# Graph attention: the attention product one graph later, and the zero-row test shared by POOL and DVE

## The diff under test

The product with v, the output projection and the store move from step graph+3 to step graph+4 on all engines. The test for rows of zeros is split: POOL adds the two halves of each row of negated scores (64 + 64 elements, 12 heads), DVE takes the maximum magnitude of those sums, and a small DVE operation (`largest`) takes the maximum of that and "the row's extreme is not zero". The addition stands on POOL after the root of h's variance and before the addition of bo. POOL's multiplication of the mean by -1 goes, since h is now made with a subtraction; a combined semaphore of POOL becomes two.

```diff
-AHEAD = {"av": -3, "h_t": 4, "o": -3, "v": 2}
+AHEAD = {"av": -4, "h_t": 4, "o": -4, "v": 2}
...
+        half_sums = sb("half_sums", [HEADS, nodes // 2])
+        max_sum = sb("max_sum", [2, HEADS])
...
-                if there(s - 3):
-                    store(s - 3)
+                if there(s - 4):
+                    store(s - 4)
...
-                nc.gpsimd.tensor_tensor(minus_mean[:, place, :], mean_var[:, place, 0:1], minus_one[:],
-                                        ALU.mult).then_inc(s_small, 1)
...
-                                        minus_mean[:, graph % RING, :], rstd[:, graph % RING, :],
-                                        ALU.add, ALU.mult).then_inc(s_h, 1)
+                                        mean_var[:, graph % RING, 0:1], rstd[:, graph % RING, :],
+                                        ALU.subtract, ALU.mult).then_inc(s_h, 1)
+
+            def halve_rows(graph):
+
+                pool.wait_ge(s_biased, quads * (graph + 1))
+
+                wait(pool, s_abs, graph)
+                of = scores[:, graph % 2, :, :, :].rearrange("p t j m -> p (t j) m")
+                nc.gpsimd.tensor_tensor(half_sums[:], of[:, :, 0:nodes // 2], of[:, :, nodes // 2:nodes],
+                                        ALU.add).then_inc(s_half_sums, 1)
...
                 if there(s + 6):
                     root_of_h(s + 6)
+                if there(s):
+                    halve_rows(s)
                 if there(s - 2):
                     add_bo(s - 2)
...
-                if there(s - 3):
+                if there(s - 4):
                     attend(s)
...
                     wait(dve, s_exp, graph - 1)
+                    wait(dve, s_half_sums, graph - 1)
                 dve.wait_ge(s_scores, quads * graph + j + 1)
...
             def zero_rows(graph):
-                of = scores[:, graph % 2, :, :, :].rearrange("p t j m -> p (t j) m")
-                dve.wait_ge(s_biased, quads * (graph + 1))
-                nc.vector.tensor_reduce(max_abs[:, graph % 2, :], of, AX_X, ALU.max,
+                dve.wait_ge(s_half_sums, graph + 1)
+                nc.vector.tensor_reduce(max_sum[:, graph % 2, :], half_sums[:], AX_X, ALU.max,
                                         apply_absolute_value=True).then_inc(s_abs, 1)
+
+            def largest(graph):
+
+                b = graph % 2
+                dve.wait_ge(s_abs, graph + 1)
+                nc.vector.scalar_tensor_tensor(
+                    out=max_abs[:, b, :], in0=minus_max[:, b, :, :].rearrange("p t j -> p (t j)"),
+                    scalar=0.0, in1=max_sum[:, b, :], op0=ALU.not_equal,
+                    op1=ALU.max).then_inc(s_largest, 1)
...
             def step(s):
                 if there(s - 1):
+                    largest(s - 1)
                     invert(s - 1)
```

More of the change, by code:

```diff
@@ L73, in attention_layer @@
         minus_half = sb("minus_half", [1])
-        minus_one = sb("minus_one", [1])
         eps_column = sb("eps_column", [1])
@@ L89, in attention_layer @@
         var_eps = sb("var_eps", [RING, 1])
-        minus_mean = sb("minus_mean", [RING, 1])
         rstd = sb("rstd", [RING, 1])
@@ L131, in attention_layer @@
         s_constants = sem("s_constants")
-        s_small = sem("s_small")
+        s_var_eps = sem("s_var_eps")
+        s_root = sem("s_root")
+        s_half_sums = sem("s_half_sums")
         s_h = sem("s_h")
@@ L157, in attention_layer @@
         s_abs = sem("s_abs")
+        s_largest = sem("s_largest")
         s_inverse = sem("s_inverse")
@@ L243, in _ @@
                 load_x(graph)
-            for s in range(graphs + 3):
+            for s in range(graphs + 4):
                 step(s)
@@ L251, in _, with add_eps @@
         def _(pool):
-            def scale_of_h(graph):
+            def add_eps(graph):
                 place = graph % RING
@@ L255, in scale_of_h @@
                 nc.gpsimd.tensor_tensor(var_eps[:, place, :], mean_var[:, place, 1:2], eps_column[:],
-                                        ALU.add).then_inc(s_small, 1)
-                nc.gpsimd.tensor_tensor(minus_mean[:, place, :], mean_var[:, place, 0:1], minus_one[:],
-                                        ALU.mult).then_inc(s_small, 1)
+                                        ALU.add).then_inc(s_var_eps, 1)
             def root_of_h(graph):
                 place = graph % RING
-                pool.wait_ge(s_small, 3 * graph + 2)
+                pool.wait_ge(s_var_eps, graph + 1)
                 nc.gpsimd.tensor_tensor(rstd[:, place, :], var_eps[:, place, :], minus_half[:],
-                                        ALU.pow).then_inc(s_small, 1)
+                                        ALU.pow).then_inc(s_root, 1)
             def make_h(graph):
-                pool.wait_ge(s_small, 3 * graph + 3)
+                pool.wait_ge(s_root, graph + 1)
                 wait(pool, s_h_t, graph - 1)
                 nc.gpsimd.tensor_scalar(h_rows[:, graph % 2, :], x_in[:, graph % X_RING, :],
-                                        minus_mean[:, graph % RING, :], rstd[:, graph % RING, :],
-                                        ALU.add, ALU.mult).then_inc(s_h, 1)
+                                        mean_var[:, graph % RING, 0:1], rstd[:, graph % RING, :],
[6 more added lines that the diff above has]
+                                        ALU.add).then_inc(s_half_sums, 1)
             def add_bo(graph):
@@ L301, in step @@
                 if there(s + 6):
-                    scale_of_h(s + 6)
+                    add_eps(s + 6)
                 if there(s + 5):
@@ L313, in _ @@
             nc.gpsimd.memset(minus_half[:], -0.5).then_inc(s_constants, 1)
-            nc.gpsimd.memset(minus_one[:], -1.0).then_inc(s_constants, 1)
             nc.gpsimd.memset(eps_column[:], EPS).then_inc(s_constants, 1)
@@ L319, in _ @@
                                     channel_multiplier=1).then_inc(s_constants, 1)
-            pool.wait_ge(s_constants, 4)
+            pool.wait_ge(s_constants, 3)
             for s in range(-6, graphs + 2):
@@ L451, in step @@
                     project_v(s)
-            pe.wait_ge(s_constants, 4)
-            for s in range(-4, graphs + 3):
+            pe.wait_ge(s_constants, 3)
+            for s in range(-4, graphs + 4):
                 step(s)
@@ L624, in factors @@
                 dve.wait_ge(s_inverse, graph + 1)
-                dve.wait_ge(s_abs, graph + 1)
+                dve.wait_ge(s_largest, graph + 1)
                 wait(dve, s_attn, tiles * (graph - 1))
@@ L684, in _ @@
             rest_of_h(-2)
-            for s in range(-1, graphs + 3):
+            for s in range(-1, graphs + 4):
                 step(s)
```

## The program it belongs to

```python
h = jnp.maximum(_layernorm(x, axis=-1), 0.0)
q = (h @ Wq.T).reshape(B, N, 12, 32)      # k the same; v with bias bv
a = jnp.einsum('bnhd,bmhd->bhnm', q, k) * 384 ** -0.5 + adj[:, None, :, :]
pad_mask = jnp.all(a == 0, axis=-1)
a = jnp.where(pad_mask[..., None], -jnp.inf, a)
a = jnp.nan_to_num(softmax(a, axis=-1))   # a row of zeros gives zeros
o = jnp.einsum('bhnm,bmhd->bnhd', a, v).reshape(B, N, 384)
return x + o @ Wo.T + bo
```

## Baseline

| what | value |
|---|---|
| median of three runs | 1237.22 us (1235.66 to 1238.31) |
| profiled execution | 1231.72 us, span 1229.8 us |
| PE busy | 1109.9 us (90%) |
| DVE busy | 1057.8 us (86%) |
| ACT busy | 890.1 us (72%) |
| POOL busy | 827.3 us (67%) |
| chain that ended last | PE 88%, issue 8%, DVE 2% |
| DMA engines | 67.4% of 16 engines' span in the main queue |

### Its profile

The page is one execution under the profiler, slowest core; times in us unless marked ns, Lnnn a source line. Parts: engine busy times, 40 slices in busy tenths (PEclk is TensorE's granted clock), DMA queues, the critical chain, the costliest instruction groups (busy, mean ns, idle before and its releaser), DMA issues.

```text
span 1229.8 us, 37772 instructions
## 1 busy us (share of the span) xinstructions
PE 1109.9 (90%) x12288; PEld 1028.4 (84%) x12288; DVE 1057.8 (86%) x4228; ACT 890.1 (72%) x3845; POOL 827.3 (67%) x1161
## 2 busy tenths in 40 slices
PE   5889988999998988999999998999999999999985
PEld 5789888988888888888888888888898888888974
DVE  4889888998988888898998888898898898898883
ACT  3777776777777777787777776777787777777762
POOL 4577667667766766766767766776776767766751
PEclk9999999999999999999999999999999999999996
DMA  5476766677676667677677666767777677667674
GB/s 169 136 221 206 235 220 212 206 238 224 214 235 217 205 226 221 217 226 231 212 231 231 215 224 202 227 218 227 224 233 227 212 233 227 211 220 220 206 217 154
DMA packets 149538, 265.27 MB, mean 216 GB/s; under 512 B 16480, under 2 KB 132960, under 8 KB 149344
## 3 DMA queue, kind: packets, MB, share of 16 engines
q1 hardware_dynamic: 149344, 262.87, 67.4%
HBM read 136.97 MB, written 125.83 MB: 214 GB/s over the span
## 4 chain that ended last, share of the span: by engine, by line
PE 88%; issue 8%; DVE 2%; ACT 1%; DMA 1%; SPq 0%
PE ps_turn L357 65%; PE ps_scores L405 9%; PE ps_turn L420 9%; PE ps_turn L370 5%; DVE scores L595 1%; ACT probs L505 1%; DMA x_in<-in_x 1%; DVE turned L612 0%; DVE out_rows L644 0%; DVE o_lo L634 0%; ACT o_hi L517 0%; SPq L182 0%; ACT qk_t L482 0%; SPq L225 0%; ACT w_o_hi L463 0%
## 5 line engine op out<-in xcount | busy, mean ns | idle before, releaser
L505 ACT ACTIVATE probs<-scores,minus_max 128x128 f32<-128x128 f32 x1536 | 597.7, 394 | 86.7 <-DVE minus_max L595 86.7
L286 POOL TENSOR_TENSOR probs<-probs,factor 128x512 f32<-128x512 f32 x384 | 388.7, 1040 | 368.5 <-DVE factor L627 368.5
L595 DVE CUSTOM_DVE_ANT_0 scores<-ps_scores,adj_in 128x128 f32<-128x128 f32 x1536 | 333.7, 285 | 6.6 <-PE ps_scores L405 5.6
L505 ACT ACTIVATION_READ_ACCUMULATOR probs<-scores,minus_max 128x1 f32 x1536 | 294.8, 192 | 0.0
L612 DVE STREAM_TRANSPOSE turned<-probs 128x1536 f32<-128x1536 f32 x128 | 226.5, 1769 | 0.6 <-POOL probs L286 0.6
L604 DVE TENSOR_REDUCE max_abs<-scores 128x12 f32<-128x1536 f32 x128 | 221.6, 1732 | 0.0
L420 PE MATMUL ps_turn<-attn_t,v_rows 128*32 128x128 f32 x3072 | 112.4, 279 | 94.7 <-issue 94.3
L420 PEld LDWEIGHTS ps_turn<-attn_t,v_rows 128*32 128x32 f32 x3072 | 80.5, 110 | 131.3 <-issue 131.3
L517 ACT ACTIVATE o_hi<-ps_turn 128x384 fp32r<-128x384 f32 x128 | 62.8, 491 | 168.6 <-PE ps_turn L420 168.6
L634 DVE TENSOR_TENSOR o_lo<-ps_turn,o_hi 128x384 fp32r<-128x384 f32 x128 | 71.3, 557 | 117.4 <-ACT o_hi L517 117.0
L357 PE MATMUL ps_turn<-h_hi,w_q_hi 128*128 128x256 f32 x576 | 168.2, 292 | 4.2 <-DVE h_lo L582 4.2
(11 more groups left out here) (50 smaller groups left out, 2561.1 us busy)
## 6 DMA issues: line engine op xcount, KB each, us to landing
aside<-turned SPq DMA_DIRECT2D x512, 192.0 KB, 3.5
attn_t<-aside SPq DMA_DIRECT2D x128, 768.0 KB, 4.3
x_in<-in_x SPq DMA_DIRECT2D x128, 192.0 KB, 3.1
out_rows_dram<-out_rows SPq DMA_DIRECT2D x128, 192.0 KB, 2.6
adj_in<-in_adj SPq DMA_DIRECT2D x128, 64.0 KB, 4.1
w_q<-in_L_gnn_Wq SPq DMA_DIRECT2D x1, 576.0 KB, 5.2
w_k<-in_L_gnn_Wk SPq DMA_DIRECT2D x1, 576.0 KB, 6.5
w_v<-in_L_gnn_Wv SPq DMA_DIRECT2D x1, 576.0 KB, 7.5
```

Of the source, the lines that this page charges most:

```text
L286: nc.gpsimd.tensor_tensor(probs[:, b, of, :], probs[:, b, of, :], factor[:, b, of].unsqueeze(2).to_broadcast([128, quads, nodes]), ALU.mul ...
L505: last = nc.scalar.activation(probs[:, b, h, :], scores[:, b, h // quads, h % quads, :], ACT.Exp, scale=-1.0, bias=minus_max[:, b, h // qu ...
L595: last = nc.vector.tensor_tensor_reduce(out=scores[:, graph % 2, t, j, :], in0=ps_scores[j][:, t * nodes:(t + 1) * nodes], in1=adj_in[:, p ...
```

## A guess before measuring

The prediction took TensorE's 8.5 us step as the bound, with POOL and the POOL-DVE loop close at 8.4 us, and allowed 8.65 us: 1237 - 128 x (9.11 - 8.65) = about 1178 us, range 1148 to 1222.

## Measured

Run time went up by 5.0%.

The changed kernel took 1299.31 us (median; 1297.97 to 1300.18) against 1237.27 us before: a ratio of 1.0502, 95% interval 1.0484 to 1.052. It is 5% slower.

What follows compares the result with a forecast made beforehand.

Steps and rivals of the forecast that it cites:

- POOL's sum: POOL's work per graph: loses a 0.19 us multiply, gains an addition of about 2.0 us, just fits, full at about 8.4 us.
- the operations between normalising and the half sums: POOL's statistics of h, after normalising in the loop with DVE: roughly 1.5 us.
- A second term: The new small operation on DVE, added by splitting the zero-row test: about 0.15 us.
- The loop: POOL to DVE and back, from normalise to normalise again: 3.0 + 1.5 + 2.0 + 0.9 + 1.0 = 8.4 us.
- TensorE's wait ahead of it: Before the attention product, 94.3 us by matmuls and 131.3 us by weight loads: should go with the product one graph later.
- the floor of this half: Time if only TensorE's wait before the attention product went: a saving of 128 x 0.61 = 78 us, to about 1159 us.
- The half sums: POOL's new addition over 768 elements with two full inputs, at the rate of its 384-element additions: about 2.0 us.
- the shorter reduction: DVE's reduction of 1.73 us should halve to about 0.9 us.
- The floor of 8.50 us a graph: Step time of the best steps before the change (610.37 to 618.87 us), against about 9.11 us per graph.
- The 8.65 us that the prediction took: Expected step per graph, with small waits because three engines are close; 9.11 us before.
- The way named for a slower outcome: POOL's strided addition beside busy DVE takes about 3 us, POOL loop 9.4 us, time about 1275 us; chance of slower 0.12.

## Looking back

### Why the prediction was wrong

**The main cause.** The change made POOL form h as (x - mean) x rstd instead of (x + minus mean) x rstd, and the subtracting form takes 1654 ns where the adding one takes 662 ns, once per graph, in a loop between POOL and DVE that the same change had closed. With that one word turned back to an addition, the operands and everything else left alone (h is then made from x plus the mean), the kernel took 1184.67 us instead of 1299.31 us; the kernel before took 1237 us. With h made from the negated mean again, as before the change, it took 667 ns.

**The step that failed** was POOL's sum. The prediction read the edit in h as a gain, a multiplication of 0.19 us less, and left h at its old size inside "1.5 us" for the operations between normalising and the half sums. The trace has 572.61 - 570.29 = 2.32 us there. The old row of h could not be carried over: the diff changed the operation's first function, and an operation with a new function on POOL is a new operation without a measured size. By the prediction's own estimate POOL would be full at 8.4 us beside TensorE's 8.5, so an error of 1 us here had to show nearly in full. (That 8.4 is itself a little more than its rows give, 8.50 - 2.07 - 0.19 + 2.0 = 8.24 us; with the addition put back, POOL's list measured 8.81 - 0.73 = 8.08 us.)

**A second term was mis-sized.** The new small DVE operation, `largest`, was put at 0.15 us, without a row for it. It measured 0.91 us on average, because it runs beside POOL's addition of bv and ends when that ends: so it was in 125 of 128 steps, and in the three where POOL stood idle it took 0.17 us. Moved behind the reciprocal and the statistics, with nothing else changed, it took 0.51 us and again ended with POOL's addition, and the kernel took 1261.78 us instead of 1299.31. The Trainium skill, "SBUF — State Buffer", section "Who interferes with whom", says that a DVE instruction with two SBUF inputs contends with a GpSimd instruction that reads SBUF, and that the order of issue decides which of two contending instructions is blocked; the trace agrees: POOL's addition began first, at 575.35 us, `largest` at 575.47 us, and they ended at 576.38 and 576.41 us. The old operation of the same kind, `factor`, takes 0.15 us; it runs while POOL stands idle and waits for it.

**The loop then adds up.** The terms are the normalisation, the operations of h, the half sums, DVE's maximum of them, and all up to the factors. Predicted: 3.0 + 1.5 + 2.0 + 0.9 + 1.0 = 8.4 us. Measured, from one normalisation to the next: 2.99 + 2.32 + 1.88 + 0.98 + 1.65 = 9.82 us. The second and last terms are the two just named (the last holds `largest`, reciprocal, statistics and factors); the others are within 0.15 us. POOL works in 9.09 of these 9.82 us, so with the slow h its own list is by itself longer than the 8.4 us that were allowed for it.

**What was right.** The attention product one graph later was expected to take away TensorE's wait ahead of it. Alone, on the kernel before, it brought that wait from 94.3 to 30.9 us by the matmuls and from 131.3 to 66.9 us by the weight loads, and the time to 1171.27 us (0.9495), where the prediction put the floor of this half at about 1159 us. The half sums took 1.84 us (predicted 2.0) and the shorter reduction 0.95 us (0.9). The loop through POOL and DVE was seen. And the forecast of 1178 us fits a kernel that the change was not: with h made by addition again and `largest` moved, the kernel took 1180.26 us. That fit is in part luck. The floor of 8.50 us a graph was the shortest of ten unequal steps (the longest, from 591.25 to 600.97 us, took 9.72 us); with the later product alone the mean step was 8.66 us, as much as TensorE's busy time alone (1108.1 / 128 = 8.66 us). The 8.65 us that the prediction took, to leave room for small waits of three engines, was about TensorE's own work. The way named for a slower outcome was a loop stretched on POOL, to 9.4 us and 1275 us, so the danger was in the right place; but it was put down to the half sums taking 3 us, and they did not.

### What to carry to other kernels

When a change fills an engine to within a few per cent of the bottleneck, size every instruction that the diff touches on that engine, also the ones that look like a tidy-up: a merged operation with another function needs a row of its own before it may be called a saving. When an operation moves or is added on DVE, look at what POOL does at that moment, and whether both read SBUF; a small operation with two SBUF inputs can cost the rest of POOL's operation. A loop that passes between two engines is summed from start to start, with waits of this kind in it, and not by each engine's busy time.

### What the runs showed of the hardware that was not expected

On POOL, tensor_scalar over 128x384 float32 with per-partition scalars took 662 to 667 ns on average as add and multiply (651 to 675 ns in four kernels) and 1653 to 1654 ns as subtract and multiply (1644 to 1661 ns in two). The adding form takes the same whether the first scalar came from POOL's own `minus_mean` or from the pair that DVE wrote, so it goes with the function. Other functions were not tried, and why the subtracting form is slower no run here shows.

A DVE scalar_tensor_tensor on 128x12 elements with two SBUF inputs lasted from 106 to 949 ns in these runs. In the changed kernel it ended with POOL's addition of bv in 125 of 128 steps, to within 0.1 us, and in 122 of 128 where it stood later in DVE's list. The reciprocal and the statistics, with one SBUF input each, ran beside the same addition and kept their 0.22 and 0.50 us.
